# z times W2 before the aggregation, with z transposed by DMA, in a two-layer graph kernel

### Which function is being tuned?

```python
# layer 0, W is 512 x 1024
agg = (adj @ x) / max(sum(adj, -1), 1e-6)
x = layernorm(x + relu(concat(x, agg) @ W.T))
# layer 1; conv(v, W, b) = Dn * (H @ (Be * (H.T @ (v @ W.T)))) + b, H = (adj != 0)
h = layernorm(relu(conv(x, W1, b1)), gamma, beta)   # z below is the normalised h, 128 x 1024
y = conv(h, W2, b2)                                 # W2 is 512 x 1024
out = layernorm(x + (y + x))
```

### What was edited?

The product with W2 comes before the aggregation: u = z W2, then y = G u. Since z is then needed transposed, its high and low parts (float16, 128 x 1024 each) are transposed by DMA from SBUF to SBUF, issued from SyncE. The stages of a graph are laid over five iterations: iteration i has adjacency and layer 0 of graph i, W1 of i - 1, z of i - 2, W2 of i - 3 and the output of i - 4. Every engine's order is written anew. x, adj, G and the scale columns get four buffers, base_y two; xw gets a PSUM bank of its own. z (float32) and both relus are on ScalarE, in one instruction of 1024 columns for z.

```diff
-            def aggregate_z(g, p):
-                for n in range(2):
...
-                    cols = slice(n * BANK, (n + 1) * BANK)
-                    pe.wait_ge(z_hi_done, g * 2 + (n + 1))
-                    hi_by_G(gz_ps[n], z_hi[:, cols], p)
-                    pe.wait_ge(z_lo_done, g * 2 + (n + 1))
-                    lo_by_G(gz_ps[n], z_lo[:, cols], p).then_inc(gz_ready[n], 1)
+            def w2_high_passes(g, p, n):
+                if n == 0:
+                    if later(g, 1):
+                        pe.wait_ge(u_lo_done, g)
...
+                    pe.wait_ge(z_transposed[p], transposes(g, p))
+                for k in range(n * KH // 2, (n + 1) * KH // 2):
+                    nc.tensor.matmul(u_ps[:, :], zT_hi[:, p, k, :], w2_hi[:, k, :], start=(k == 0), stop=False)
+                    nc.tensor.matmul(u_ps[:, :], zT_hi[:, p, k, :], w2_lo[:, k, :], start=False, stop=False)
+            def w2_low_passes(g, p):
+                for k in range(KH):
+                    done = nc.tensor.matmul(u_ps[:, :], zT_lo[:, p, k, :], w2_hi[:, k, :], start=False,
+                                            stop=(k == KH - 1))
+                done.then_inc(u_ready, 1)
+            def aggregate_u_high(g, p):
...
+                pe.wait_ge(u_hi_done, g + 1)
+                nc.tensor.matmul(y_ps[:, :], G_hi[:, p, :], u_hi[:, :], start=True, stop=False)
+                nc.tensor.matmul(y_ps[:, :], G_lo[:, p, :], u_hi[:, :], start=False, stop=False)
+            def aggregate_u_low(g, p):
+                pe.wait_ge(u_lo_done, g + 1)
+                nc.tensor.matmul(y_ps[:, :], G_hi[:, p, :], u_lo[:, :], start=False, stop=True).then_inc(y_ready, 1)
```

TensorE's order in one iteration, without the conditions for the first and last graphs:

```diff
-                layer0(i + 1); aggregate_z(i); make_G(i + 2); layer1_w2(i)
-                aggregate_x1(i + 1); layer1_w2_rest(i); transpose_adj(i + 2); layer1_w1(i + 1)
+                xw_high_passes(i); aggregate_u_low(i - 4); l0_high_passes(i); xw_low_passes(i)
+                aggregate_x1_high(i - 1); transpose_adj(i); l0_low_passes(i)
+                w2_high_passes(i - 3, 0); aggregate_x1_low(i - 1); neighbours_high(i); make_G(i + 1)
+                w2_high_passes(i - 3, 1); neighbours_low(i)
+                w1_high_passes(i - 1, 0); w2_low_passes(i - 3); w1_high_passes(i - 1, 1)
+                w1_low_passes(i - 1, 0); w1_low_passes(i - 1, 1); aggregate_u_high(i - 3)
```

SyncE, ScalarE and VectorE where they meet z and u:

```diff
+            def z_complete(g):
+                sp.wait_ge(z_hi_done, g + 1)
+                sp.wait_ge(z_lo_done, g + 1)
                 if later(g, 2):
+                    sp.wait_ge(u_ready, g - 1)
+            def transpose_z(p):
+                sp.dma_start_transpose(zT_hi[:, p, :, :], z_hi[:, :]).then_inc(z_transposed[p], 16)
+                sp.dma_start_transpose(zT_lo[:, p, :, :], z_lo[:, :]).then_inc(z_transposed[p], 16)
...
             def iteration(i, e):
...
                     load_adj(i + ADJ_AHEAD, e)
...
-                    load_x(i + X_AHEAD, 1 - e)
-                store(i, e)
+                    load_x(i + X_AHEAD, (e + 3) % 4)
+                    z_complete(i - 2)
+                    store(i - 4, e % 2)
+                    transpose_z(e % 2)
...
+            def z_full(g):            # ScalarE; was VectorE, in two halves
+                nc.scalar.activation(z[:, :], h[:, :], ACT.Identity, bias=nbh[:, :], scale=sdh[:, 1:2]).then_inc(
+                    z_done, 1)
+            def z_high(g, p):
+                act.wait_ge(nbh_done, g + 1)
+                if later(g, 1):
+                    act.wait_ge(z_transposed[1 - p], transposes(g - 1, 1 - p))
+                nc.scalar.activation(z_hi[:, :], h[:, :], ACT.Identity, bias=nbh[:, :], scale=sdh[:, 1:2]).then_inc(
+                    z_hi_done, 1)
...
-                for n in range(2):    # VectorE, gzT_low
-                    nc.vector.scalar_tensor_tensor(out=gzT_lo[:, c], in0=gz_ps[n][:, :], ...
+                nc.vector.scalar_tensor_tensor(out=u_lo[:, :], in0=u_ps[:, :], scalar=U_SCALE, in1=u_hi[:, :],
+                                               op0=ALU.mult, op1=ALU.subtract).then_inc(u_lo_done, 1)
-                nc.vector.tensor_scalar_max(h[:, BANK:DH], h[:, BANK:DH], 0.0).then_inc(h_relued[1], 1)
```

More of the change, by code:

```diff
@@ L22 @@
 AGG_SCALE = 8.0
+U_SCALE = 2.0 ** -12
 MAX_FLOOR = 2.0 ** -100
@@ L31, in within, with is_first, stores, transposes @@
 def within(g, graphs):
-    return not isinstance(g, int) or g < graphs
+    return not isinstance(g, int) or 0 <= g < graphs
+def is_first(g):
+    return isinstance(g, int) and g == 0
 def loads(g, p):
+    return (g - p) * 4 + 16
+def stores(g, p):
     return (g - p) * 8 + 16
+def transposes(g, p):
+    return (g - p) * 16 + 32
 def two_layer_graph_kernel(nc, x_pair, adj_pair, W0T, W1T, b1, gamma_beta, W2T, b2, out):
@@ L49, in two_layer_graph_kernel @@
     HALVES = DH // BANK
-    ADJ_AHEAD, X_AHEAD = 4, 3
-    assert NODES == P and D == BANK and DH == 2 * BANK and GRAPHS % 2 == 0 and GRAPHS >= 8
+    PIECES = 4
+    ADJ_AHEAD, X_AHEAD, LAST = 4, 3, 4
+    assert NODES == P and D == BANK and DH == 2 * BANK and GRAPHS % 4 == 0 and GRAPHS >= 16
     with ExitStack() as ctx:
@@ L117, in two_layer_graph_kernel @@
         z_lo = sb("z_lo", [P, DH], F16)
-        gzT_hi = sb("gzT_hi", [P, DH], F16)
-        gzT_lo = sb("gzT_lo", [P, DH], F16)
+        zT_hi = sb("zT_hi", [P, 2, KH, P], F16)
+        zT_lo = sb("zT_lo", [P, 2, KH, P], F16)
+        u_hi = sb("u_hi", [P, D], F16)
+        u_lo = sb("u_lo", [P, D], F16)
         bias_y = sb("bias_y", [P, D])
-        base_y = sb("base_y", [P, D])
+        base_y = sb("base_y", [P, 2, D])
         r1 = sb("r1", [P, D])
@@ L143, in two_layer_graph_kernel @@
         gx_ps = bank("gx_ps")
[L144 to L148 removed]
+        u_ps = bank("u_ps")
+        xw_ps = bank("xw_ps")
+        top_ps = [y_ps, u_ps]
         w0_loaded = [sem(f"w0_loaded{j}") for j in range(PIECES)]
@@ L234, in iteration @@
             def iteration(i, e):
+                if not isinstance(i, int):
+                    sp.compute_val(i + 1)
+                    sp.compute_val(i - 1)
+                    sp.compute_val(i - 3)
                 if within(i + ADJ_AHEAD, GRAPHS):
@@ L237, in iteration @@
                 if within(i + X_AHEAD, GRAPHS):
-                    load_x(i + X_AHEAD, 1 - e)
-                store(i, e)
+                    load_x(i + X_AHEAD, (e + 3) % 4)
+                if within(i - 2, GRAPHS):
+                    z_complete(i - 2)
+                if within(i - 4, GRAPHS):
+                    store(i - 4, e % 2)
+                if within(i - 2, GRAPHS):
+                    transpose_z(e % 2)
             load_adj(0, 0)
@@ L257, in _ @@
                 sp.dma_start(stage_a[:, ks, :], w2_dram[:, ks, :]).then_inc(w2_loaded[j], 16)
[L258 to L264, removed]
+            load_x(2, 2)
+            load_adj(3, 3)
+            for i in range(4):
+                iteration(i, i)
+            with sp.Fori(4, GRAPHS - 8, 4) as i:
+                for e in range(4):
                     iteration(i + e if e else i, e)
-            for i in range(GRAPHS - ADJ_AHEAD - 2, GRAPHS):
-                iteration(i, i % 2)
+            for i in range(GRAPHS - 8, GRAPHS + LAST):
+                iteration(i, i % 4)
             sp.wait_ge(stored[0], 8 * GRAPHS)
@@ L403, in aggregate_z, with w1_high_passes @@
-            def aggregate_z(g, p):
-                for n in range(2):
[L406 to L410, removed]
-                    pe.wait_ge(z_hi_done, g * 2 + (n + 1))
-                    hi_by_G(gz_ps[n], z_hi[:, cols], p)
-                    pe.wait_ge(z_lo_done, g * 2 + (n + 1))
-                    lo_by_G(gz_ps[n], z_lo[:, cols], p).then_inc(gz_ready[n], 1)
+            def w1_high_passes(g, n):
+                if later(g, 1):
+                    pe.wait_ge(h_biased[n], g)
+                else:
+                    pe.wait_ge(w_lo_done, W2_AT)
+                pe.wait_ge(gxT_hi_done, g + 1)
+                cols = slice(n * BANK, (n + 1) * BANK)
+                hi_passes(h_ps[n], gxT_hi, [w1_hi[:, k, cols] for k in range(KD)],
+                          [w1_lo[:, k, cols] for k in range(KD)], True)
@@ L480, in _ @@
-            iteration(0, 0)
-            iteration(1, 1)
-            with pe.Fori(2, GRAPHS - 4, 2) as i:
-                for e in range(2):
+                    pe.wait_ge(top_found, 1)
+                pe.wait_ge(u_hi_done, g + 1)
[4 more added lines that the diff above has]
+                nc.tensor.matmul(y_ps[:, :], G_hi[:, p, :], u_lo[:, :], start=False, stop=True).then_inc(y_ready, 1)
@@ new lines, in _ @@
+            pe.wait_ge(ident_made, 1)
+            def iteration(i, e):
+                if within(i, GRAPHS):
+                    xw_high_passes(i)
+                if is_first(i - 2):
+                    spread_max(1)
+                if within(i - 4, GRAPHS):
+                    aggregate_u_low(i - 4, e)
+                if within(i, GRAPHS):
+                    l0_high_passes(i)
```

(256 more changed lines are left out.)

406 lines of the change are left out of this document (107 added, 299 removed).

### What did one profiled run look like?

One profiled execution on the slowest core, in us unless ns is written; L12 is line 12 of the kernel. 1 busy time (PEld: TensorE's weight loads), 2 busy tenths in 40 slices (PEclk: granted clock), 3 DMA queues, 4 the chain that ended last, 5 costly groups with the idle time before them and its releaser, 6 DMA issues.

```text
span 2491.3 us, 45371 instructions
## 1 busy us (share of the span) xinstructions
PE 2454.0 (99%) x14598; PEld 1556.6 (62%) x14598; DVE 2206.0 (89%) x6181; ACT 977.7 (39%) x1946; POOL 12.4 (0%) x20
## 2 busy tenths in 40 slices
PE   5999999999999999999999999999999999999998
PEld 3666666666666666666666666666666666666664
DVE  8888888888888888888888888888888888888887
ACT  4334433443343344334433343343343333433433
POOL 1000000000000000000000000000000000000000
PEclk7999999999999999999999999999999999999999
DMA  4111111111111111111111111111111111111110
GB/s 148 46 54 48 44 51 48 48 44 55 45 47 44 55 48 44 48 51 48 44 55 44 48 44 55 48 44 46 53 48 44 54 45 48 44 55 48 44 53 18
DMA packets 58319, 124.73 MB, mean 50 GB/s; under 512 B 6384, under 2 KB 22784, under 8 KB 58304
## 3 DMA queue, kind: packets, MB, share of 16 engines
q1 hardware_dynamic: 58048, 123.76, 14.8%
q0 software_dynamic: 256, 0.79, 0.1%
HBM read 90.97 MB, written 33.55 MB: 50 GB/s over the span
## 4 chain that ended last, share of the span: by engine, by line
PE 98%; DVE 1%; DMA 0%; SPq 0%; issue 0%; ACT 0%; DVEq 0%; ACTq 0%
PE h_ps L302 14%; PE h_ps L308 14%; PE h_ps L303 14%; PE y_ps L302 9%; PE y_ps L303 9%; PE y_ps L308 9%; PE l_ps L303 5%; PE l_ps L302 5%; PE l_ps L308 5%; PE gz_ps L317 2%; PE gz_ps L324 2%; PE gz_ps L318 2%; PE adj_ps L340 1%; PE l_ps L370 1%; PE l_ps L372 1%; PE l_ps L369 1%
## 5 line engine op out<-in xcount | busy, mean ns | idle before, releaser
L302 PE MATMUL h_ps<-w_hi,gxT_hi 128*128 128x512 f16 x1024 | 389.3, 380 | 4.3 <-DVE w_lo L879 4.3
L303 PE MATMUL h_ps<-w_lo,gxT_hi 128*128 128x512 f16 x1024 | 389.2, 380 | 0.0
L302 PE MATMUL y_ps<-w_hi,gzT_hi 128*128 128x512 f16 x1024 | 388.6, 379 | 0.1
L303 PE MATMUL y_ps<-w_lo,gzT_hi 128*128 128x512 f16 x1024 | 388.5, 379 | 0.0
L814 DVE SCALAR_TENSOR_TENSOR h<-h_ps,dn,b_all 128x512 f32<-128x512 f32 x256 | 192.2, 751 | 108.4 <-PE h_ps L308 106.2
L519 ACT ACTIVATE gzT_hi<-gz_ps 128x512 f16<-128x512 f32 x256 | 152.8, 597 | 286.4 <-PE gz_ps L324 277.2
L308 PE MATMUL h_ps<-w_hi,gxT_lo 128*128 128x512 f16 x1024 | 263.7, 380 | 0.0
L308 PE MATMUL y_ps<-w_hi,gzT_lo 128*128 128x512 f16 x1024 | 262.6, 379 | 0.0
L494 ACT ACTIVATE h<-h 128x512 f32<-128x512 f32 x128 | 80.6, 630 | 415.1 <-DVE h L814 415.1
L302 PE MATMUL h_ps<-w_hi,xT_hi 128*128 128x512 f32 x512 | 228.2, 446 | 7.5 <-DVE h L814 5.7
L303 PE MATMUL h_ps<-w_lo,xT_hi 128*128 128x512 f32 x512 | 204.0, 398 | 0.0
(11 more groups left out here) (122 smaller groups left out, 4844.2 us busy)
## 6 DMA issues: line engine op xcount, KB each, us to landing
x_in<-in_x_pair SPq DMA_DIRECT2D x128, 512.0 KB, 3.6
out<-y_out SPq DMA_DIRECT2D x128, 256.0 KB, 2.0
adj_in<-in_adj_pair SPq DMA_DIRECT2D x128, 128.0 KB, 2.0
stage_a<-in_W0T SPq DMA_DIRECT2D x4, 512.0 KB, 6.6
stage_b<-in_W1T SPq DMA_DIRECT2D x4, 512.0 KB, 9.5
stage_a<-in_W2T SPq DMA_DIRECT2D x4, 512.0 KB, 7.6
b_all<-in_b POOLq DMA_DIRECT2D x1, 512.0 KB, 5.6
b_all<-in_b POOLq DMA_DIRECT2D x1, 256.0 KB, 5.9
```

The source lines that it names most:

```text
L302: nc.tensor.matmul(ps[:, :], hi[:, k * P:(k + 1) * P], w_hi[k], start=(first and k == 0), stop=False)
L303: nc.tensor.matmul(ps[:, :], hi[:, k * P:(k + 1) * P], w_lo[k], start=False, stop=False)
```

### What were the times without the change?

| | before |
|---|---|
| time, median of 3 | 2492.49 us |
| profiled execution, its own time | 2493.06 us |
| its span | 2491.3 us |
| TensorE busy | 2454.0 us, 99% |
| VectorE busy | 2206.0 us, 89% |
| ScalarE busy | 977.7 us, 39% |
| share of TensorE in the chain that ended last | 98% |
| TensorE idle from 2450 us to the end | about 10 us |
| VectorE, 128x512: one z copy, the relu, one low part of gz | 544, 427, 675 ns |
| load of x, 512 KB, from issue to landing | 3.6 us |
| DMA moved | 124.73 MB |

### Faster or slower?

The kernel now needs 3.3% less time.

| | before | after |
|---|---|---|
| time, median | 2492.93 us (2491.81 to 2493.97, 4 runs) | 2411.61 us (2411.47 to 2413.21, 4 runs) |
| ratio, 95% interval | | 0.9673 [0.9661, 0.9685] |
| span of the profiled execution | 2491.3 us | 2409.8 us |
| one graph in the steady part | 19.05 us | 18.37 us |
| TensorE, VectorE, ScalarE busy | 99%, 89%, 39% | 98%, 77%, 44% |

What follows compares the result with a forecast made beforehand. The prediction took TensorE's column time to bound the kernel: 2492 us less 91 us (0.71 us a graph over 128 graphs) gave 2401 us, between 2385 and 2432, with the ends taken to about cancel.

Steps and rivals of the forecast that it cites:

- TensorE sets the end, 19.05 us a graph: Steady part, 1000 to 2000 us: TensorE's column time sets the end, busy without a pause; one graph costs 19.05 us.
- 0.71 us a graph less, 91 us in all: TensorE's aggregation: 24 matmuls (1.36 us) become three wide ones (0.65 us), saving 0.71 us a graph, 91 us over 128.
- VectorE sheds 2.2 us a graph and fits: VectorE loses two z copies, one relu and one low part, about 2.2 us a graph, and fits into 18.3 us.
- The transposes have about 10 us and hide: Two new 256 KB DMA transposes a graph have about 10 us between z's low part and the next iteration's W2 products.
- The danger that the prediction named: Transposes sharing one queue take over 15 us a graph, making the kernel about 2560 us; slower was given 0.12.
- the loop of z and transposes: In the slower case, z and the DMA transposes form a loop of some 19.6 us; slower was given 0.12.
- The ends cancel: Outside the steady part: the longer drain and the earlier filling should about cancel, so nothing was added to the sum.

### Why was the prediction right?

The main cause is the time that TensorE spends on columns. The kernel is 81.3 us faster (2492.93 to 2411.61 us), because with the product by W2 done first three matmuls of 512 columns (1536 columns, 0.65 us a graph) replace 24 of 128 (3072 columns, 1.36 us) in the aggregation of layer 1's second convolution, and TensorE is the engine that never idles in the steady part. With 24 matmuls of 128 columns put back alone (the 12 that cover what the three wide ones do, each issued twice), in the new order and with all else of the change in place, the kernel took 2510.33 us, more than before the change.

**TensorE sets the end, 19.05 us a graph.** Right. It is busy for all of the 1000 us from 1000 to 2000 us in both traces.

**0.71 us a graph less, 91 us in all.** Right in kind, and a little too large. The kernel took 10.6 us more than the forecast of 2401 us; 4.7 of them lie in this term (91 less 86.2) and 4.8 at the ends (below); the rest is rounding and a time before that came out 0.4 us higher. A graph went from 19.05 to 18.37 us, 0.67 us less by the averages (19.047 and 18.373), 86 us in all. The sum counted columns alone and took no account of which matmul stands next to which. The new order puts four short float16 matmuls ahead of a wide float32 one, and from the first of them to the matmul behind the wide one it is 0.51 us where the sum of the five is 0.46. In the trace a float32 weight load keeps the next load off for 0.11 us and a float16 one for 0.056, which accounts for the 0.05 us, though no run changed a load alone. With the four moved two places later, a graph took 18.31 us and the kernel 2403.11 us, 8.5 us less than the change. That this is close to the 2401 us of the sum is partly luck: a graph then takes 0.74 us less than before, more than the sum's 0.71, and the ends still cost some 4 us. The kernel before had such a boundary too: its short products by G stood ahead of the small float32 product, which took 0.27 us there and takes 0.22 in the new order behind a float32 one, and the sum had carried the 0.27 over. So the two cancel, and the 0.03 us that the change lacks to its sum lies in other boundaries, which no run took apart.

**VectorE sheds 2.2 us a graph and fits.** It fits, and sheds more: its busy time fell by 2.8 us a graph, from 17.0 (0.89 of 19.05 us) to 14.2 (0.77 of 18.37). It was also rightly left out of the sum: in the old order, with three wide products of W1 left out (0.65 us a graph) and VectorE's work whole, the kernel took 2413.26 us with VectorE busy 0.92 of the time. So what is taken from TensorE at such a place is gained without VectorE being relieved; and with VectorE relieved and the 24 short matmuls put back nothing was gained.

**The transposes have about 10 us and hide.** Right. In the trace it is 10.9 us from the first issue to the products that use zT (1006.69 to 1017.58 us): the pair is complete after 4.6 us, 6.3 us before TensorE wants it. With plain copies in place of the transposes, so that z isn't transposed, a graph took the same 18.37 us. The danger that the prediction named, transposes that take too long, is real, but it starts below the 15 us a graph that it gave: with four pairs a graph instead of one, the last pair was complete 12.8 us after the first issue, TensorE waited for zT in every graph, a graph took 20.39 us and the kernel 2690.76 us in a single run. That run delays the pair and doesn't show the loop of z and transposes by which the prediction explained the danger. The Trainium skill, "DMA: Bandwidth & Descriptors", section "Rules for kernel authors", advises to issue a DMA early and wait on its semaphore late, so that its fixed cost overlaps with compute; this trace agrees, with the pair complete 6.3 us before its first use.

**The ends cancel.** Not quite. The spans less 128 graphs are 53.3 us before (2491.3 - 128 x 19.047) and 58.1 us after (2409.8 - 128 x 18.373), 4.8 us against the change. At the start the idle time is alike (27 us before in the first 60 us, 28 us after in the first 120). At the end the last graph's z goes through the DMA queue with nothing left for TensorE: it waits 4.4 us for zT and 1.9 us for u, where the kernel before waited 3.9 us once. After the wait of 3.5 us ahead of the last graph's products with W2 its matmuls follow each other at 0.43 us for some 5 us, instead of 0.216, at a granted clock of 0.50, which is 1.2 GHz. The kernel before had a slow stretch there too, of about 3 us (from 2477.7 to 2480.7). How the 4.8 us divide between idle time and clock wasn't separated by a run.

**What stays open.** The old order could have used most of a cut in TensorE's work (2413.26 us), but not at any place: with 12 of the matmuls that aggregate z left out it took 2450.59 us, because the rest no longer covered ScalarE's conversion ahead of W2, and TensorE idled 0.33 us a graph. Whether z times W2 first would pay in the old order wasn't tried. In the kernel before, the low part of z was complete at 1012.53 us and TensorE came to z at 1012.65, so other work would have to stand between them to cover the 4.6 us that a pair of transposes takes from issue to landing.

### What carries over to other kernels?

Where TensorE never idles, count the columns of an aggregation on either side of a projection: the narrower side (512 instead of 1024 features) was worth 0.67 us a graph, and a layout change by DMA cost nothing in the steady part because it landed 6.3 us before it was wanted. Read that slack from issue, landing and first use: a delay of 8.3 us cost 2.0 us in each iteration. At the end of the program nothing covers it. Sum the matmuls of an order with their neighbours: placing four short float16 matmuls ahead of a float16 one and not ahead of a float32 one gained 8.5 us here. When work is cut from the critical engine, ask which wait of another engine that work was covering.

### What did the runs show of the hardware?

A weight load of 128x128 took 190 ns in float32 and 98 ns in float16, and the load behind it began after 110 and 56 ns. A short float16 matmul and a wide float32 one behind it took about 0.05 us more than their sum; moving four short matmuls off such a boundary gained 8.5 us over the kernel. The Trainium skill, "TensorE: Matmul & The Clock Gate", section "Back-to-back issue gap", says that in a stream of weight loads and matmuls the spacing is set by both. At this boundary the trace agrees: a float32 load held the next load off for 110 ns, where a short matmul takes 56 ns. The same section puts the sustained spacing at about 81 ns for 128 columns and 131 ns for 512; here float16 matmuls stood 56 and 216 ns apart at a granted clock of 1.00, and the measurement decides.

A DMA transpose of 256 KB of float16 within SBUF occupied SyncE's queue for 1.3 us, where an ordinary load took 0.33, landed 3.3 us after its issue, and the DMA share rose from 0.14 to 0.30. The plain copy of the same bytes landed after 2.3 to 2.5 us with a share of 0.22. With four pairs a graph, at a share of 0.69, the loads of x still landed in 3.6 us, against 3.5 with one pair.
